# Second layer's mixing product in token form, with the mean taken out of the matrix in the setup

### What does this kernel compute?

```python
t = _to_tokens(x)                                  # (16, 2304, 64)
t = t + _L1_attn_ref(_ln_t(t), Wk, Wq, Wv)
t = t + _L1_ffn_ref(_ln_t(t), gate_w, gate_b, weight1, weight2)

def _L1_attn_ref(x, Wk, Wq, Wv):
    K = jnp.einsum('bnd,hkd->bhnk', x, Wk)
    Q = jnp.einsum('bnd,hkd->bhnk', x, Wq)
    V = jnp.einsum('bnd,hed->bhne', x, Wv)
    KtV = jnp.einsum('bhnk,bhne->bhke', K, V)
    return jnp.einsum('bhnk,bhke->bne', Q, KtV)

def _ln_t(v, eps=1e-05):
    m = jnp.mean(v, axis=-1, keepdims=True)
    s = jnp.var(v, axis=-1, keepdims=True)
    return (v - m) / jnp.sqrt(s + eps)
```

### Which lines change?

The normalised tokens are (t - mean) x rstd, token by token, so their product with M is ((t - mean) @ M) x rstd. The matrices K^T Q of the heads have their mean over one index taken out once in the setup, which makes (t - mean) @ M equal to t @ M. The mixing product is then nine products of 128 columns with blocks of `t_now` as weights; its result lies in token form, is scaled by rstd and added to `t_tok`, a token copy of the image that stays uncentred. The "back" of the first norm is gone. The second norm starts from `t_tok` at once; three units "new" bring the result back to `t_now`. A turn has 21 units instead of 24. Many places move to other tiles.

```diff
@@ -27,7 +27,7 @@
-DEN_AT, NORM_DEN_AT, PROJECT_AT, RESIDUAL_AT = (2, 4, 5, 7), 8, 14, 16
+DEN_AT, NORM_DEN_AT, PROJECT_AT, RESIDUAL_AT = (2, 4, 6, 6), 7, 12, 13
...
@@ -221,10 +221,11 @@
+        head_mean = sb("head_mean", [P, HEADS // 2])
...
-        x_tok, sq = sb("x_tok", [P, 2 * NT, C]), sb("sq", [P, 2 * NT, C])
+        t_tok, x_tok, sq = (sb(n, [P, 2 * NT, C]) for n in ("t_tok", "x_tok", "sq"))
...
@@ -246,7 +247,7 @@
-        mix_copied = sem("mix_copied")
+        mix_copied, scaled = sem("mix_copied"), sem("scaled")
...
@@ -275,7 +276,7 @@
-        SHIFT_AT = (72, 80, 88, 90)
+        SHIFT_AT = (71, 86, 87, 89)
...
@@ -284,24 +285,24 @@
-        IN_AT, BACK_AT = ((16, 18, 19), (66, 68, 70)), ((48, 52, 53), (98, 100, 101))
-        SUM_AT, CENTRE_AT, SQUARE_AT = (25, 72), (25, 75), ((33, 34, 38), (78, 79, 81))
-        VAR_AT, RSTD_AT, NORM_AT = (39, 82), (41, 88), (42, 92)
-        for r in range(2):
-            plan += [(IN_AT[r][i], "in", (r, i), "a") for i in range(NT // 3)]
-            plan += [(BACK_AT[r][i], "back", (r, i), "a") for i in range(NT // 3)]
-        plan += [(47, "gram", (), "v"), (50, "gram_v", (), "a"), (55, "mix", (), "v")]
-        plan += [((58, 60, 63)[c], "mixed", (c,), "v") for c in range(NCH)]
-        plan += [((103, 106)[c], "logits", (c,), "v") for c in range(COLS // 2 // LCH)]
+        IN_AT, NEW_AT, BACK_AT = (16, 18, 21), (67, 74, 80), (91, 97, 98)
+        SUM_AT, CENTRE_AT, SQUARE_AT = (24, 63), (24, 65), ((34, 36, 37), (72, 74, 79))
+        VAR_AT, RSTD_AT, NORM_AT = (40, 81), (42, 86), (42, 88)
+        plan += [(IN_AT[i], "in", (i,), "a") for i in range(NT // 3)]
+        plan += [(46, "gram", (), "v"), (48, "gram_v", (), "a"), (52, "mix", (), "v")]
+        plan += [((54, 60, 62)[i], "mixed", (i,), "v") for i in range(NT // 3)]
+        plan += [(NEW_AT[i], "new", (i,), "a") for i in range(NT // 3)]
+        plan += [(BACK_AT[i], "back", (i,), "a") for i in range(NT // 3)]
+        plan += [((100, 104)[c], "logits", (c,), "v") for c in range(COLS // 2 // LCH)]
...
-        assert L % 2 == 0 and plan[-1][3] == plan[-2][3] == "v"
+        assert plan[-1][3] == plan[-2][3] == "v"
...
         def bank_of(i):
...
-            return u_ps[(UNITS + i) % 2]
+            return u_ps[i % 2]
...
         def reads_before(i, engine):
...
@@ -316,14 +317,12 @@
         def wait_bank(pe, n, i):
...
-            former = plan[i - 2]
-            seen = reads_before(i - 1, former[3]) if i >= 1 else -1
...
-                seen = i - 1
-            if former[3] == "v":
-                pe.wait_ge(read_v, n * L_V + (UNITS + seen))
+                pe.wait_ge(read_v, n * L_V + UNITS)
+            elif plan[i - 2][3] == "v":
+                pe.wait_ge(read_v, n * L_V + (UNITS + reads_before(i - 1, "v")))
...
-                pe.wait_ge(read_a, n * L_A + seen)
+                pe.wait_ge(read_a, n * L_A + reads_before(i - 1, "a"))
...
@@ -389,7 +388,7 @@
-                sp.wait_ge(read_v, n * L_V + (UNITS + upto("mixed")))
+                sp.wait_ge(read_a, n * L_A + upto_a("new"))
...
@@ -426,21 +425,20 @@
-                r, i = what
-                if r == 0:
-                    pe.wait_ge(t_written, n * NSB + 1)
-                elif i == 0:
+                pe.wait_ge(t_written, n * NSB + 1)
+                for x in range(3):
+                    m = 3 * what[0] + x
+                    last = nc.tensor.transpose(bank[:, x * P:(x + 1) * P], t_now[:, m * P:(m + 1) * P], ident[:, :])
+            elif kind in ("new", "back"):
+                if kind == "new":
...
+                else:
+                    pe.wait_ge(normalised, n * 2 + 2)
+                tokens = t_tok if kind == "new" else x_tok
...
-                    m = 3 * i + x
-                    last = nc.tensor.transpose(bank[:, x * P:(x + 1) * P], t_now[:, m * P:(m + 1) * P], ident[:, :])
-            elif kind == "back":
-                r, i = what
-                pe.wait_ge(normalised, n * 2 + (r + 1))
-                for x in range(3):
-                    m = 3 * i + x
+                    m = 3 * what[0] + x
...
-                                               x_tok[:, 2 * m:2 * m + 2, :].rearrange("p h c -> p (h c)"), ident[:, :])
+                                               tokens[:, 2 * m:2 * m + 2, :].rearrange("p h c -> p (h c)"), ident[:, :])
...
@@ -460,14 +458,14 @@
-                c, = what
...
-                pe.wait_ge(read_a, n * L_A + upto_a("back", 0))
-                last = nc.tensor.matmul(bank[:, 0:CHUNK], mix_m[:, :], xn[:, c * CHUNK:(c + 1) * CHUNK],
-                                        start=True, stop=True)
+                for x in range(3):
+                    m = 3 * what[0] + x
+                    last = nc.tensor.matmul(bank[:, x * P:(x + 1) * P], t_now[:, m * P:(m + 1) * P], mix_m[:, :],
+                                            start=True, stop=True)
...
-                pe.wait_ge(read_a, n * L_A + upto_a("back", 1))
+                pe.wait_ge(read_a, n * L_A + upto_a("back"))
...
@@ -585,13 +583,10 @@
-                r, m = what
-                if r == 0 and m == 0:
-                    act.wait_ge(tok_stored, n * 16 + 16)
-                out, src, func, args = x_tok[:, 6 * m:6 * m + 6, :].rearrange("p m c -> p (m c)"), bank[:, 0:3 * P], ACT.Copy, {}
-            elif kind == "back":
-                r, m = what
-                out, src, func, args = xn[:, m * 3 * P:(m + 1) * 3 * P], bank[:, 0:3 * P], ACT.Copy, {}
+                out, src, func, args = t_tok[:, 6 * what[0]:6 * what[0] + 6, :].rearrange("p m c -> p (m c)"), bank[:, 0:3 * P], ACT.Copy, {}
+            elif kind in ("new", "back"):
+                channels = t_now if kind == "new" else xn
+                out, src, func, args = channels[:, what[0] * 3 * P:(what[0] + 1) * 3 * P], bank[:, 0:3 * P], ACT.Copy, {}
...
@@ -633,12 +628,14 @@
-        per_channel = lambda x: x[:, :].unsqueeze(2).to_broadcast([P, 2 * NT, C])
+        per_channel = lambda x: x.unsqueeze(2).to_broadcast([P, x.shape[1], C])
...
         def centre_tokens(pool, n, r):
...
-            nc.gpsimd.tensor_tensor(x_tok[:, :, :], x_tok[:, :, :], per_channel(tok_mean), ALU.subtract).then_inc(centred, 1)
+            if r == 0:
+                pool.wait_ge(tok_stored, n * 16 + 16)
+            nc.gpsimd.tensor_tensor(x_tok[:, :, :], t_tok[:, :, :], per_channel(tok_mean[:, :]), ALU.subtract).then_inc(centred, 1)
...
         def _(pool):
@@ -685,8 +682,11 @@
-                cols = slice(what[0] * CHUNK, (what[0] + 1) * CHUNK)
-                nc.vector.tensor_tensor(t_now[:, cols], t_now[:, cols], bank[:, 0:CHUNK], ALU.add).then_inc(read_v, 1)
+                some = slice(6 * what[0], 6 * what[0] + 6)
+                by_token = bank[:, 0:3 * P].rearrange("p (m c) -> p m c", c=C)
+                nc.vector.tensor_tensor(by_token, by_token, per_channel(rstd[:, some]), ALU.mult).then_inc(scaled, 1)
+                dve.wait_ge(scaled, n * (NT // 3) + (what[0] + 1))
+                nc.vector.tensor_tensor(t_tok[:, some, :], t_tok[:, some, :], by_token, ALU.add).then_inc(read_v, 1)
...
@@ -722,8 +722,11 @@
         def token_means(dve, n, r):
...
-            dve.wait_ge(read_a, n * L_A + upto_a("in", r))
-            nc.vector.tensor_reduce(tok_sum[:, :], x_tok[:, :, :], AX.X, ALU.add).then_inc(sum_done, 1)
+            if r == 0:
+                dve.wait_ge(read_a, n * L_A + upto_a("in"))
+            else:
+                dve.wait_ge(read_v, n * L_V + (UNITS + upto("mixed")))
+            nc.vector.tensor_reduce(tok_sum[:, :], t_tok[:, :, :], AX.X, ALU.add).then_inc(sum_done, 1)
...
@@ -735,7 +738,7 @@
         def normalise_tokens(dve, n, r):
...
-            nc.vector.tensor_tensor(x_tok[:, :, :], x_tok[:, :, :], per_channel(rstd), ALU.mult).then_inc(normalised, 1)
+            nc.vector.tensor_tensor(x_tok[:, :, :], x_tok[:, :, :], per_channel(rstd[:, :]), ALU.mult).then_inc(normalised, 1)
...
         def _(dve):
@@ -763,11 +766,13 @@
+            heads = y_ps[0][:, 0:HALF_HEADS].rearrange("d (h c) -> d h c", c=C)
+            nc.vector.tensor_reduce(head_mean[:, :], heads, AX.X, ALU.add).then_inc(qk_t_ready, 1)
+            dve.wait_ge(qk_t_ready, 2)
+            nc.vector.tensor_scalar(head_mean[:, :], head_mean[:, :], 1 / C, None, ALU.mult).then_inc(qk_t_ready, 1)
+            dve.wait_ge(qk_t_ready, 3)
...
-                last = nc.vector.tensor_copy(qk_t[:, :, h * C:(h + 1) * C],
-                                             y_ps[0][:, 0:HALF_HEADS].rearrange("d (h c) -> d h c", c=C))
-                if h == 0:
-                    last.then_inc(qk_t_ready, 1)
+                last = nc.vector.tensor_tensor(qk_t[:, :, h * C:(h + 1) * C], heads, per_channel(head_mean[:, :]), ALU.subtract)
...
@@ -802,7 +807,7 @@
-                    dve.wait_ge(read_a, n * L_A + upto_a("in", 1))
+                    dve.wait_ge(read_a, n * L_A + upto_a("new"))
...
```

### What did one profiled run look like?

One profiled execution on the slowest core, in us unless ns is written; L12 is line 12 of the kernel. 1 busy time (PEld: TensorE's weight loads), 2 busy tenths in 40 slices (PEclk: granted clock), 3 DMA queues, 4 the chain that ended last, 5 costly groups with the idle time before them and its releaser, 6 DMA issues. The chain is left out here.

```text
span 1983.7 us, 86363 instructions
## 1 busy us (share of the span) xinstructions
PE 1816.5 (92%) x34568; PEld 1089.0 (55%) x34568; DVE 1433.5 (72%) x1303; ACT 1536.5 (77%) x2243; POOL 1529.9 (77%) x818
## 2 busy tenths in 40 slices
PE   8489999999999999999999999999999999997667
PEld 4255555555555565555555555556565555554352
DVE  5467677777778776777777777777777777777654
ACT  6378788888888888888888888888888888886330
POOL 0169798888899898989898889889898989896210
PEclk9789999999999999999999999999999999998688
DMA  9811211111101112121211111111112121211376
GB/s 262 255 39 39 58 39 58 39 45 39 57 22 46 44 39 58 38 58 39 58 39 54 43 45 39 36 36 51 46 39 58 39 58 39 58 39 52 112 277 192
DMA packets 56013, 132.94 MB, mean 67 GB/s; under 512 B 15723, under 2 KB 16619, under 8 KB 54827
## 3 DMA queue, kind: packets, MB, share of 16 engines
q1 hardware_dynamic: 55355, 126.07, 20.7%
q10 hardware_dynamic: 240, 0.88, 0.2%
HBM read 78.10 MB, written 38.63 MB: 59 GB/s over the span
## 5 line engine op out<-in xcount | busy, mean ns | idle before, releaser
L669 POOL TENSOR_TENSOR sampled_acc_g<-sampled_acc_g,sampled_probs_g 128x768 f32<-128x768 f32 x672 | 1246.1, 1854 | 89.1 <-ACT sampled_probs_g L624 44.8
L483 PE MATMUL sampled_s_ps<-sampled_q,sampled_k 97*32 97x384 f16 x13840 | 896.2, 332 | 57.1 <-ACT sampled_probs_g L624 36.8
L824 DVE TENSOR_REDUCE sampled_acc_v<-sampled_probs_v 128x768 f32<-128x2304 f32 x288 | 810.9, 2816 | 179.9 <-ACT sampled_probs_v L624 164.8
L624 ACT ACTIVATE sampled_probs_v<-sampled_s_ps 128x768 f32<-128x768 f32 x864 | 699.6, 810 | 146.7 <-PE sampled_s_ps L483 102.7
L624 ACT ACTIVATE sampled_probs_g<-sampled_s_ps 128x768 f32<-128x768 f32 x864 | 701.2, 812 | 125.0 <-PE sampled_s_ps L483 99.6
L483 PEld LDWEIGHTS sampled_s_ps<-sampled_q,sampled_k 97*32 97x32 f16 x13840 | 335.5, 97 | 335.0 <-ACT sampled_probs_g L624 112.6
L570 PE MATMUL sampled_y_ps<-sampled_probs_v,sampled_v 128*32 128x192 f32 x6912 | 451.8, 333 | 0.0
L570 PE MATMUL sampled_y_ps<-sampled_probs_g,sampled_v 128*32 128x192 f32 x6912 | 448.3, 330 | 0.6 <-issue 0.6
L669 POOL TENSOR_TENSOR sampled_acc_g<-sampled_probs_g 128x768 f32<-128x768 f32 x96 | 193.9, 2020 | 94.5 <-ACT sampled_probs_g L624 94.5
L570 PEld LDWEIGHTS sampled_y_ps<-sampled_probs_g,sampled_v 128*32 128x32 f32 x6912 | 210.4, 111 | 98.4 <-issue 27.6
L570 PEld LDWEIGHTS sampled_y_ps<-sampled_probs_v,sampled_v 128*32 128x32 f32 x6912 | 196.6, 111 | 115.3 <-issue 56.6
(11 more groups left out here) (161 smaller groups left out, 1353.6 us busy)
## 6 DMA issues: line engine op xcount, KB each, us to landing
t_all<-sampled_t_now SPq DMA_DIRECT2D x17, 576.0 KB, 3.3
sampled_q<-qk_hi SPq DMA_DIRECT2D x66, 144.0 KB, 2.8
sampled_k<-qk_hi SPq DMA_DIRECT2D x66, 144.0 KB, 3.1
sampled_v<-v_scr SPq DMA_DIRECT2D x33, 288.0 KB, 3.6
x_in<-in_x SPq DMA_DIRECT2D x32, 288.0 KB, 4.6
sampled_feat<-in_x SPq DMA_DIRECT2D x32, 288.0 KB, 4.3
x_tok_scr<-sampled_x_tok SPq DMA_DIRECT2D x16, 576.0 KB, 2.8
out<-sampled_f_later SPq DMA_DIRECT2D x32, 288.0 KB, 4.2
```

What stands on the lines that cost most here:

```text
L483: last = nc.tensor.matmul(s_ps[t % 2][g * CI:(g + 1) * CI, b, 0:HALF], k[j][:, kt * P + g * CI:kt * P + (g + 1) * CI], q[j][:, cols], star ...
L624: nc.scalar.activation(probs_of(t).rearrange("p (b i) -> p b i", b=2), s_ps[t % 2][:, :, 0:HALF], ACT.Exp).then_inc(exp_done, 1)
L669: nc.gpsimd.tensor_tensor(acc[:, :], first, probs_of(t), ALU.add).then_inc(add_g, 2 if kt == 3 else 1)
L824: nc.vector.tensor_reduce(acc_of(sbi, done % BATCHES)[:, :], probs_v[:, low:low + BATCH, :].rearrange("p r i -> p i r"), AX.X, ALU.add).th ...
```

### What were the times without the change?

| | |
|---|---|
| median of 3 runs | 1987.38 us (1978.92 to 1993.55) |
| the profiled execution | 1987.35 us, span 1983.7 us, mean granted clock 0.96 |

### Did it help?

| | before | after |
|---|---|---|
| median | 1987.14 us (12 runs, 1978.92 to 1994.24) | 1973.80 us (12 runs, 1969.86 to 1976.45) |
| profiled execution | 1987.35 us, span 1983.7 us | 1970.69 us, span 1969.0 us |
| mean granted clock over all runs | 0.961 (20 later runs) | 0.957 |

The account below looks back on a forecast made before the run. The prediction took TensorE to bound the loop over images. From 1987 us it subtracted 12 for TensorE's work and 7 for the Gram wait, giving 1968 us, with a range of 1952 to 1992.

Parts of the forecast that it names:

- TensorE bounds the whole loop: Loop over images: TensorE sets the time; ScalarE (85%) and VectorE (76%) are not full, so nothing is counted for either.
- step 2: TensorE's work per image: nine transposes dropped, mixing product made finer; net 0.75 us less, 12 us over 16 images.
- VectorE's extra multiplies: VectorE gains a multiply per three blocks, about 1.9 us per image; counted as nothing in the forecast time.
- The transposes give 1.64 us per image: First norm's way back on TensorE: nine transposes dropped at 0.182 us each, 1.64 us of busy time per image.
- nine products of 128 columns cost 0.89 more than three of 384: Mixing product: 18 records at an estimated 0.202 us, 3.63 us per image, replace six of 0.456, 2.74 us.
- Half of the Gram wait of 0.9 us comes back: Ahead of the product reading the Gram matrix: VectorE copies before its 2.8 us reduction, returning about half, 7 us in all.
- A turn of 110.7 us: Loop over images: the length of one image, from 664 us taken as six images.
- the forecast's way to slower: Gaps shrink at Gram product, Gram copy and way back; VectorE late 1 to 2 us at two places, near 2020 us.

### Why was the prediction right in direction, and where its steps failed?

The main cause of the outcome: TensorE has less to do in the one long stretch where it sets the pace. Tiles 48 to 66 of each image went from 22.07 to 19.74 us. The way back of the first norm is the main part: with its nine transposes and three copies left out alone, the kernel took 1974.94 instead of 1989.23 us, 14 us where the whole change gives 13, with the same mean granted clock (0.957) as the kernel after. The moved places win 1.54 us per image in tiles 48 to 66, where the wait of TensorE for VectorE's copy of the Gram matrix goes, and lose 1.74 in others.

1. *TensorE bounds the whole loop, and ScalarE (85%) and VectorE (76%) are not full, so nothing is counted for them.* This step failed. ScalarE is busy 95% of tiles 6 to 48 and 97% of tiles 66 to 84. A bare tile (one without a unit) comes there every 0.74 us where TensorE could make one in 0.65, and its overlapping records hide that. So less work on TensorE is only in part less time: 1.57 us of records per image went (step 2), and its busy time fell by 0.79 us (102.57 to 101.77, over 15 images). Some 0.2 to 0.3 us of the difference is the clock (below); the rest, near 0.5 us, is put down to this pacing. Two stretches show the unequal price. With one unit of scores less (0.35 us of records) tiles 66 to 84 became 0.11 us shorter, and with that unit and one of logits more (1.06 us of records together) tiles 84 to 102 became 1.64 us longer, 0.26 of it a new wait.

   The new places as a whole cost 1.74 us per image: with the change at the places of before, tiles 6 to 48 take 36.38 us and tiles 66 to 108 take 41.10, at its own places 36.94 and 42.28. That the places cost it is shown; how much of it is ScalarE's pace is not, as no run changed ScalarE's speed. In the profiled image three quarters of the growth of these stretches is idle time of TensorE (1.20 of 1.59 us), some 0.3 of which stood in tiles 0 to 6 before. No unit was moved out of tiles 6 to 48, which grew too. VectorE's extra multiplies, put at 1.9 us per image where three of 0.55 make 1.65, took 1.70; nothing was counted for them.

2. *The transposes give 1.64 us per image, and nine products of 128 columns cost 0.89 more than three of 384.* The first size held for busy time (0.182 us each, before and after). The second was mis-sized: a record of 128 columns took 0.156 us, not 0.202. With the finer product alone in the kernel before, the mixing had 2.81 us of records per image instead of 2.74, and tiles 48 to 66 grew by 0.07 us. So TensorE's records fell by 1.57 us per image, more than twice the forecast of 0.75, but not all of it reached the end. With the way back alone left out, those tiles shrank by 0.93 us, and the Gram wait grew from 0.88 to 1.29 us.

3. *Half of the Gram wait of 0.9 us comes back, 7 us.* This step failed, and it is the one that made 13 out of 19. The wait itself went altogether. But the forecast counted it as time gained, and TensorE's total idle time stayed: 4.50 us per image before, 4.53 after. In its place there are 0.3 us more at the turn of the loop, a third wait of 0.28 us for an exponential between tiles 36 and 39 where there were two, and 0.26 us ahead of the second norm's way back: 0.85 us for 0.88. The latter was the forecast's way to slower, at a tenth of the size feared.

4. *A turn of 110.7 us.* It is 107.1 us. The figure came from the first and the last transpose out of `t_now`, which are of different norms. It entered no term.

The measured 1974 us lies within the range of 1952 to 1992, and the forecast of 1968 came near it partly by luck. It was 12 us for TensorE's work and 7 for the wait. Measured, TensorE's busy time gave 13 us (0.79 x 16 = 12.6) and its idle time nothing. The 12 fit because two errors cancel: 25 us of TensorE's records went and not 12, as the 128-column products are cheaper than forecast, and about half of these 25 us did not become time.

The granted clock is a second account that any small change meets. With the Gram wait alone moved away (one tile later for one product), tiles 48 to 66 became 0.65 us shorter and the kernel only 3 us faster of 14 expected: 1.46 us more per image ran at half of the clock behind the turn of the loop, and tiles 0 to 6 became 0.59 us longer. The change as a whole has 0.73 us more per image at half clock than the kernel before (3.90 against 3.17), and 0.957 against 0.961 as the mean granted clock of all runs. By what a microsecond at half costs in the kernel before (1.0 us for 3.4) and in the run just told (0.59 for 1.46), that took 3 to 5 us back, an estimate. Both kernels with four images to a turn, where the clock is full but for 0.73 us per image, still differ by 12.7 us; but the kernel before also loses a quarter of its Gram waits in that form, 3.8 us, so the pair does not show that the clock took nothing. It has four runs each and no interval of its own.

### What carries over to other kernels?

Cut a loop's turn into stretches at the same instruction in both traces and ask of each stretch which engine is full; here the mean shares (96%, 85%) named one bound, and by stretches there are two that alternate. TensorE that is "100% busy" may still be paced: compare the start-to-start time of its bare tile with that of the engine it feeds. Price a unit of work by the stretch in which it stands, and when one wait vanishes, add up all waits of the engine before counting it as gained.

### What did the runs show of the hardware?

- The turn of the loop costs more than its wait. TensorE stood 3.1 us at each turn, waiting for the exponentials, and right behind that wait the granted clock was often 0.5 for 3.4 or 6.8 us, nowhere else in the loop. Turns of the kernel before, from one Gram product to the next, with none of it took 105.8 to 106.4 us, with 3.4 us of it 106.9 to 107.6, with 6.8 us 108.3 to 108.7. Twelve of 16 turns fewer took off 61 us, 3%, of which 3.8 us were Gram waits that went too. The Trainium skill, in "TensorE: Matmul & The Clock Gate", HAM oscillation, says that idle gaps of the array drop its clock to half in the middle of a kernel. The traces agree in part. With four images to a turn the clock was 1.2 GHz behind each of the three turns left between images 2 and 15, and 2.4 GHz elsewhere in that stretch. With one image to a turn it fell behind 10 of 15 turns of the kernel before and stayed at 2.4 GHz behind the other five, with the same wait.
- The number of turns with the half clock differs between kernels of nearly the same length: 10 in the kernel before, 15 in the one whose Gram product stands a tile later, with the same wait at the turn. The lowest and highest run of before are 15 us apart, those of after 7 us.
- A product of 128 f32 columns with full weights takes TensorE little more per column than one of 384: 18 records took 2.81 us, 6 took 2.74.
